# A transformer block's schedule: kept copy removed, deeper ring of probabilities, first stage and issue of transfers rearranged

### What does this kernel compute?

```python
x  = layernorm(hid) * g1 + b1
Q, K, V = x @ U @ V' (+ bias), for every head      # low rank, 48
scores = causal(Q @ K.T / 4);  attn = softmax(scores)
h  = hid + (attn @ V) @ out_U @ out_V + out_b
x2 = layernorm(h) * g2 + b2
a  = h + gelu(x2 @ fc1_U @ fc1_V + fc1_b) @ fc2_U @ fc2_V + fc2_b
x3 = layernorm(hid + a)
y  = fp8_round(bf16(x3) / s_in) @ fp8_round(kernel / s_k) * s_in * s_k + bias   # bf16
out = layernorm(x3 + y)
```

### Which lines change?

The kept copy goes: VectorE computes `h * rstd + y` from h itself, tile by tile. The ring of probabilities has 4 places of 512 columns where it had 2, and the scratch of dynamic transfers is set to 2 KB. The cast of the middle part moves from VectorE to ScalarE. The sends of the high part of the first half, and two of four stores, are issued by ScalarE's queue. The short vectors `columns` come as the first columns of `hidden`, not by a load of their own. The first normalization goes by pairs of tiles, where it went by four. All ranks and some durations of the scheduler have other values; a patience for GpSimd is new, and 400 ns more of `warm` work is asked for ahead of a `max` step.

```diff
+PROBS = 4
-    ring = 2 * BANK // CHUNKS[c][1]
+    ring = PROBS * BANK // CHUNKS[c][1]
-MAX_LEAD = (28.3, 12.4, 1136.9, -194.3)
-RANK_FIRST = -2333.7
-RANK_SCORES = (-2532.8, -1932.2, -1104.8, -798.1)
-RANK_VALUES = (-156.3, 2878.3, 6156.6, -883.0)
+MAX_LEAD = (296.4, 52.8, 761.2, -48.2)
+RANK_FIRST = 1665.7
+RANK_SCORES = (-4718.2, -1012.2, 1502.3, 2996.6)
+RANK_VALUES = (3122.2, 948.5, 5737.5, 4130.4)
...
-PATIENCE = {"pe": 1.6, "act": 83.3, "dve": 238.2}
+PATIENCE = {"pool": 345.5, "pe": 75.4, "act": 60.2, "dve": 254.3}
...
+WARM_MARGIN = 400
...
-        norm(1, group, hf, RANK_X1 - 5 if hf else -100, lambda t: [f"x{hf}"])
+        for pr in range(2 * hf, 2 * hf + 2):
+            norm(1, range(2 * pr, 2 * pr + 2), pr, RANK_X1 - 5 if hf else -100, lambda t: [f"x{hf}"])
...
-                step("qk.rest", a, "dve", 1230, rank, [("qk.hi", a)] + ([pending["qk.lo"][k - 3]] if k > 2 else []))
-                step("qk.lo", a, "pool", 1200, rank, [("qk.rest", a)])
+                step("qk.rest", a, "dve", 660, rank, [("qk.hi", a)] + ([pending["qk.lo"][k - 3]] if k > 2 else []))
+                step("qk.mid", a, "act", 500, rank, [("qk.rest", a)])
+                step("qk.lo", a, "pool", 1200, rank, [("qk.mid", a)])
...
-                    step("send", (hf, f, w, n), "sp", SEND_ISSUE * (3 - n), rank + RANK_SEND[hf], [(source, (hf, f, w))])
+                    step("send", (hf, f, w, n), "act" if (hf, n) == (0, 0) else "sp", SEND_ISSUE * (3 - n), rank + RANK_SEND[hf], [(source, (hf, f, w))])
...
-                n = int((gap - 100) / (56 if warm_at(free["pe"]) else 107))
+                n = int((gap - 100 + WARM_MARGIN * (entry[0] == "max")) / (56 if warm_at(free["pe"]) else 107))
...
-        probs = sb("probs", [P, 2 * HG * BANK])
-        x = sb("x", [P, T, D])
+        probs = sb("probs", [P, PROBS * HG * BANK])
+        x_in = sb("x", [P, COLS + T * D])
+        cols, x = x_in[:, 0:COLS], x_in[:, COLS:COLS + T * D].rearrange("p (t d) -> p t d", d=D)
...
-                eng.tensor_scalar(x2[:, in_buffer(t), :], h_sb[:, t, :], mv[3][:, t, 0:1], rstd[3][:, t:t + 1],
-                                  ALU.subtract, ALU.mult).then_inc(x2_ok, 1)
...
+            def qk_middle(hf, f, w):
+
+                k = th("qk.rest", hf, f, w)
+                need(act, qk_r, k)
+                act.activation(part_of(f, w, 1), qk_rest[:, (k - 1) % 2, :], ACT.Copy).then_inc(qk_mid, 1)
...
-                need(dve, qk_r, k)
-                dve.tensor_copy(part_of(f, w, 1), qk_rest[:, (k - 1) % 2, :]).then_inc(qk_mid, 1)
...
-                dve.tensor_tensor(h_sb[:, there, :].rearrange(flat), x2[:, here, :].rearrange(flat), yb[:, here, :].rearrange(flat), ALU.add).then_inc(ffn_sum, 1)
+                for t in pairs(c)[pr]:
+                    last = dve.scalar_tensor_tensor(out=h_sb[:, t, :], in0=h_sb[:, t, :], scalar=rstd[3][:, t:t + 1], in1=yb[:, in_buffer(t), :],
+                                                    op0=ALU.mult, op1=ALU.add)
+                last.then_inc(ffn_sum, 1)
...
-    nc = _bacc.Bacc("TRN2", target_bir_lowering=False, num_devices=NCORES)
+    nc = _bacc.Bacc("TRN2", target_bir_lowering=False, num_devices=NCORES, dynamic_dma_scratch_size=2048)
```

More of the change, by code:

```diff
@@ L44 @@
 FOLDS = ((0, 0), (1, 0), (0, 1), (1, 1), (2, 0), (2, 1))
+COLS = 4 * C + 4 + F
 FC_ROW = C * R_MLP + FF + F * R_MLP + D
@@ L122, in probs_used @@
     here = [x for x in before if CHUNKS[BLOCKS[x[0]][0]][1] == CHUNKS[c][1]]
-    ring = 2 * BANK // CHUNKS[c][1]
+    ring = PROBS * BANK // CHUNKS[c][1]
     return len(before) - ring + 1 if len(here) >= ring else len(before) - len(here)
-MAX_LEAD = (28.3, 12.4, 1136.9, -194.3)
-RANK_FIRST = -2333.7
-RANK_SCORES = (-2532.8, -1932.2, -1104.8, -798.1)
-RANK_VALUES = (-156.3, 2878.3, 6156.6, -883.0)
[L132 to L141, removed]
-PATIENCE = {"pe": 1.6, "act": 83.3, "dve": 238.2}
-POOL_ROUNDS, POOL_KEEPS = (0, 1, 2), (0, 1, 2, 3)
+MAX_LEAD = (296.4, 52.8, 761.2, -48.2)
+RANK_FIRST = 1665.7
+RANK_SCORES = (-4718.2, -1012.2, 1502.3, 2996.6)
+RANK_VALUES = (3122.2, 948.5, 5737.5, 4130.4)
+RANK_CHAIN, RANK_NORM = 1146.1, -707.4
+RANK_SEND = (845.0, -924.8)
+MLP_LATE = (-215.5, 3783.3, -906.5, -1848.8)
+MLP_LAG = (-1108.8, -14.4, 3046.7, -1507.8)
+MLP_STEP = 245.9
+RANK_QK = ((-764.8, 1073.2), (4273.0, 1847.1))
+RANK_V = (1829.5, 6692.4)
+RANK_FOLD = (1786.0, -6084.4)
+RANK_LOAD = -444.6
+RANK_X1, RANK_FOLD_O, RANK_FFN_W = -394.5, 4920.5, 6867.2
+PATIENCE = {"pool": 345.5, "pe": 75.4, "act": 60.2, "dve": 254.3}
+POOL_ROUNDS = (0, 1, 2)
 F2_PARTS = 8
@@ L156 @@
 DYN_TABLE = True
-PORT = {"dve": ("ln1_apply", "ln2_apply", "ln3_apply", "ln4_apply", "x2_keep", "quant", "ffn_w", "ffn_sum", "max_join", "quant_p"),
-        "pool": ("qk.lo", "add_biases", "residual", "quant_p", "x2_keep")}
+PORT = {"dve": ("ln1_apply", "ln2_apply", "ln3_apply", "ln4_apply", "quant", "ffn_w", "ffn_sum", "max_join", "quant_p"),
+        "pool": ("qk.lo", "add_biases", "residual", "quant_p")}
 HOPS = {("act", "pe"): 250, ("dve", "pe"): 215, ("pool", "pe"): 290, ("pe", "act"): 212, ("pe", "dve"): 250, ("pe", "pool"): 300}
[L160 to L163, removed]
+ARRIVE = {"x0": 6400, "q0": 8700, "k0": 10300, "q1": 12200, "k1": 14100, "v": 17900, "x1": 19000}
+TRANSFER = {"send": (250, 1900), "max_place": (100, 1900), "load": (0, 1900)}
+LATE_LOADS = {"row": 1540, "ffn": 770, "out": 1540, "fc": 4800}
+SEND_ISSUE = 645
 TILING = 97
+WARM_MARGIN = 400
 WINDOW, WARMS, COOLS = 3413, 0.8, 0.3
@@ L208, in schedule @@
                 k = len(pending["qk.hi"])
-                step("qk.rest", a, "dve", 1230, rank, [("qk.hi", a)] + ([pending["qk.lo"][k - 3]] if k > 2 else []))
-                step("qk.lo", a, "pool", 1200, rank, [("qk.rest", a)])
+                step("qk.rest", a, "dve", 660, rank, [("qk.hi", a)] + ([pending["qk.lo"][k - 3]] if k > 2 else []))
+                step("qk.mid", a, "act", 500, rank, [("qk.rest", a)])
+                step("qk.lo", a, "pool", 1200, rank, [("qk.mid", a)])
             for w in range(2):
-                for n, source in enumerate(("qk.hi", "qk.rest", "qk.lo")):
-                    step("send", (hf, f, w, n), "sp", SEND_ISSUE * (3 - n), rank + RANK_SEND[hf], [(source, (hf, f, w))])
+                for n, source in enumerate(("qk.hi", "qk.mid", "qk.lo")):
+                    step("send", (hf, f, w, n), "act" if (hf, n) == (0, 0) else "sp", SEND_ISSUE * (3 - n), rank + RANK_SEND[hf], [(source, (hf, f, w))])
                 info[("placed", (hf, f, w))] = ("dma", 0, 0, [("send", (hf, f, w, 2))], None)
@@ L249, in schedule @@
         step("max_rows.out", (b,), "act", 60 + 0.84 * w, early - RANK_CHAIN, [("max_rows", (b,))] + [("m_placed", (b - 2,))] * (b > 1))
-        step("max_place", (b,), "sp", 700, early - RANK_CHAIN, [("max_rows.out", (b,))])
+        step("max_place", (b,), "sp", 870 if w == BANK else 720, early - RANK_CHAIN, [("max_rows.out", (b,))])
         info[("m_placed", (b,))] = ("dma", 0, 0, [("max_place", (b,))], None)
@@ L290, in schedule @@
         step("residual", (c,), "pool", 640 * n, r + 2 * MLP_STEP, [("out_proj.out", (c, last))])
-        norm(2, ts, c, r + 2 * MLP_STEP, lambda t: [("out_proj.out", pair_of(t))], behind("ffn_sum", last_pair))
+        norm(2, ts, c, r + 2 * MLP_STEP, lambda t: [("out_proj.out", pair_of(t))], behind("x2_t", C - 1))
         for ch in range(C):
@@ L308, in schedule @@
         norm(3, ts, c, r + 14 * MLP_STEP, lambda t: [("fc2_v.out", pair_of(t))], behind("ffn_sum", last_pair))
-        for t in ts:
-            step("x2_keep", (t,), "pool" if c in POOL_KEEPS else "dve", 1300 if c in POOL_KEEPS else 330, r + 18 * MLP_STEP, [("ln3_pow", (c,))])
         for part in range(3):
@@ L323, in schedule @@
             step("ffn.out", (c, pr), "act", 140 + 215 * k, r + 18 * MLP_STEP, [("ffn", (c, pr))] + behind("ffn_sum", last_pair))
-            step("ffn_sum", (c, pr), "dve", 160 + 540 * k, r + 18 * MLP_STEP, [("ffn.out", (c, pr)), ("x2_keep", (pair[-1],))])
+            step("ffn_sum", (c, pr), "dve", 120 + 560 * k, r + 18 * MLP_STEP, [("ffn.out", (c, pr)), ("ln3_apply", (pair[-1],))])
         norm(4, ts, c, r + 19 * MLP_STEP, lambda t: [("ffn_sum", pair_of(t))])
-        step("store", (c,), "sp", 500, r + 20 * MLP_STEP, [("ln4_apply", (ts[-1],))])
+        step("store", (c,), "sp" if c in (0, NC - 1) else "act", 500, r + 20 * MLP_STEP, [("ln4_apply", (ts[-1],))])
     reader = {"qk": "qk.rest", "scores": "exp", "values": "out_copy"}
@@ L413, in schedule @@
             if gap > 300 and (("scores", (0, 0, 0)) not in done or not pending["out_norm"] and entry[0] != "out_norm"):
-                n = int((gap - 100) / (56 if warm_at(free["pe"]) else 107))
+                n = int((gap - 100 + WARM_MARGIN * (entry[0] == "max")) / (56 if warm_at(free["pe"]) else 107))
                 order.append(("warm", (len(order), n)))
                 keep(free["pe"], at - 100)
+                at += (WARM_MARGIN - 100) * (entry[0] == "max")
```

(84 more changed lines are left out.)

4 lines of the change are left out of this document (1 added, 3 removed).

### What does the profiler show before the change?

The page is one execution under the profiler, slowest core; times in us unless marked ns, Lnnn a source line. Parts: engine busy times, 40 slices in busy tenths (PEclk is TensorE's granted clock), DMA queues, the critical chain, the costliest instruction groups (busy, mean ns, idle before and its releaser), DMA issues.

```text
span 248.2 us, 6537 instructions; the slowest of 8 cores (244.9 to 248.2 us)
## 1 busy us (share of the span) xinstructions
PE 229.9 (93%) x2311; PEld 148.8 (60%) x2311; DVE 177.2 (71%) x574; ACT 136.4 (55%) x299; POOL 87.0 (35%) x153
## 2 busy tenths in 40 slices
PE   7799879999899999998999999989999999989970
PEld 7674556645444444484654454657777778878960
DVE  6333938998968788869858897896889900643794
ACT  0224300355366775755684741766788997876520
POOL 8573510227179400106001321086730300562731
PEclk9979979999999999999999999999999999999997
DMA  4994699047600050000000000000000020000002
GB/s 74 229 233 112 182 253 189 0 118 207 190 5 2 5 213 4 0 4 0 2 3 1 1 4 1 4 0 3 3 4 3 3 87 0 4 4 0 3 4 85
DMA packets 9409, 13.88 MB, mean 56 GB/s; under 512 B 1312, under 2 KB 7936, under 8 KB 9152
## 3 DMA queue, kind: packets, MB, share of 16 engines
q1 hardware_dynamic: 9232, 13.44, 21.1%
q10 hardware_dynamic: 144, 0.01, 0.1%
HBM read 6.01 MB, written 1.05 MB: 28 GB/s over the span
## 4 chain that ended last, share of the span: by engine, by line
PE 72%; DVE 9%; DMA 6%; SPq 6%; issue 4%; POOL 1%; ACT 0%; DVEq 0%; POOLq 0%
PE bank L1012 13%; PE bank L1033 12%; PE bank L1051 12%; SPq L701 6%; PE bank L1095 6%; PE bank L950 6%; PE bank L1101 5%; PE bank L1069 5%; DMA early_u<-q_fold 4%; PE bank L934 3%; PE bank L1036 2%; PE bank L986 2%; PE bank L997 2%; PE bank L1088 2%; DVE st L1174 1%
## 5 line engine op out<-in xcount | busy, mean ns | idle before, releaser
L863 ACT ACTIVATE probs<-bank 128x512 f32<-128x512 f32 (+3 forms) x172 | 82.2, 527 | 37.6 <-PE bank L1036 24.0
L1236 DVE CUSTOM_DVE_ANT_0 trash<-bank,mask 128x128 bf16<-128x128 f32 (+3 forms) x128 | 58.9, 485 | 12.9 <-PE bank L1012 12.4
L1033 PE MATMUL bank<-slots 112*128 112x128 bf16 (+3 forms) x400 | 54.9, 243 | 1.5 <-DMA slots<-m_rows 1.3
L1012 PE MATMUL bank<-slots 112*128 112x512 bf16 (+1 forms) x192 | 50.2, 330 | 3.7 <-DMA slots<-early_p 2.2
L1233 DVE TENSOR_REDUCE mx<-bank 128x1 f32<-128x512 f32 x64 | 44.0, 687 | 9.6 <-PE bank L1012 7.7
L1033 PEld LDWEIGHTS bank<-slots 112*128 112x128 bf16 x400 | 31.2, 97 | 24.9 <-ACT probs L863 13.4
L1051 PE MATMUL bank<-probs,vs 128*17 128x128 f32 (+3 forms) x800 | 39.6, 322 | 0.0
L1012 PEld LDWEIGHTS bank<-slots 112*128 112x128 bf16 x192 | 17.0, 98 | 22.2 <-issue 5.7
L804 POOL TENSOR_SCALAR m_part<-mx 128x4 bf16<-128x4 f32 (+2 forms) x16 | 4.0, 247 | 68.7 <-DVE mx L1244 54.5
L764 POOL TENSOR_TENSOR rstd<-var_eps,half_neg 128x1 f32<-128x1 f32 (+2 forms) x14 | 11.1, 790 | 45.1 <-DVE var_eps L1188 44.8
L934 PE MATMUL bank<-warm_zero 128*128 128x128 bf16 x323 | 24.6, 237 | 1.6 <-DVE bank L1128 1.6
(11 more groups left out here) (116 smaller groups left out, 322.6 us busy)
## 6 DMA issues: line engine op xcount, KB each, us to landing
slots<-early_p SPq DMA_DIRECT2D x48, 128.0 KB, 2.5
fc_w<-fc SPq DMA_DIRECT2D x1, 1280.0 KB, 6.8
x<-hidden SPq DMA_DIRECT2D x2, 512.0 KB, 11.9
early_u<-q_fold SPq DMA_DIRECT2D x2, 432.0 KB, 12.4
early_u<-k_fold SPq DMA_DIRECT2D x2, 432.0 KB, 13.1
early_u<-v_fold SPq DMA_DIRECT2D x1, 864.0 KB, 14.3
out<-early_x SPq DMA_DIRECT2D x1, 512.0 KB, 2.7
row<-rows SPq DMA_DIRECT2D x1, 385.0 KB, 3.6
```

The source lines that it names most:

```text
L863: act.activation(p[:, u * at_once:(u + 1) * at_once, lo:w], ps[:, :, lo:w], ACT.Exp, scale=SCALE).then_inc(exp_done, 1)
L1012: pe.matmul(dst[:, 0:k1 - k0], queries(slice(0, KM), g * HG + hh, i * P, P), keys(slice(0, KM), g * HG + hh, k0, k1 - k0), start=True, sto ...
L1033: last = pe.matmul(dst[:, k * w + lo:(k + 1) * w], keys(slice(0, KM), h, j * P, P), queries(slice(0, KM), h, q0 + lo, w - lo), start=True, ...
L1236: dve.tensor_tensor_reduce(trash[:, k % TRASH, 0:w], a[:, 0:w], mask[:, HALF - w:HALF], 1.0, 3.0 * NEG, ALU.add, ALU.max, dst).then_inc(ro ...
```

### What were the times without the change?

| what | before |
|---|---|
| median time, us | 252.7 |
| profiled execution's own time, us | 249.94 |
| its span on the slowest core, us | 248.2 |
| TensorE busy, us (share of the span) | 229.9 (93%) |
| VectorE busy | 177.2 (71%) |
| ScalarE busy | 136.4 (55%) |
| GpSimd busy | 87.0 (35%) |
| `warm` matmuls (L934), us, part of TensorE's | 24.6 |
| mean granted clock of the cores | 0.974 to 0.987 |

### What did the forecast say?

The prediction took TensorE to bound the kernel from 68 us on, and the placing of Q and K to hold the start before that. Its terms, 3 + 1 + 1 = 5 us, took 252.7 to 247.7 us, range 241 to 254.5.

### What happened to the run time?

Faster: a run takes 4.3% less time than it did.

The kernel after takes 239.75 us (239.11 to 240.09), where the kernel before, timed beside it, takes 252.41 us: a ratio of 0.957, 95% interval 0.946 to 0.968. Ratios go by fast executions alone, and two of these four of the kernel before (252.70 and 252.82 us), one of the four with only the start's order new (247.68 us) and three of the ten with the old order on the new operations (267.52 to 277.70 us) are left out of them, so a ratio is not always the quotient of the two medians beside it. By the medians the gain is 12.7 us, by the ratio 4.3% or 10.9 us.

The account below looks back on a forecast made before the run.

Parts of the forecast that it names:

- The new ranks: 0: Scheduler's order of steps: TensorE is full already, so new ranks close few gaps and open as many; 0, widest error.
- Issues on ScalarE: 3 us: Start, placing of Q and K: six of twelve issues leave the queue for ScalarE's, 4.2 us of queue, counted as 3 us.
- The cast: 1 us: Eight casts of 0.43 us leave VectorE, 3.4 us, partly at 58 to 68 us; ScalarE adds a hop, so 1 us.
- The ring: 1 us: Exponentials run ahead of products with values, but most idle time ahead of them waits for TensorE's scores; 1 us.
- The kept copy: 0: GpSimd loses 11.3 us of kept copies, but that engine has much room, so 0.

### Why was the prediction right, and which step of it missed?

The direction was right; the size was too small, 5 us forecast and 12.7 measured by the medians (10.9 by the ratio 0.957), with the time 1.25 us under the low end of the range. And the direction came out for another reason than the one given: the new operations and the ring, which were to bring all 5 us, brought 1.5 us by themselves, and the order, which was to bring nothing, brought the rest. That part was luck.

**Main cause.** The order in which the engines take their steps. With the order of the kernel after on the operations of the kernel before (only the kept copy gone and the ring deepened, which that order needs) the kernel took 241.6 us, where the kernel after took 239.75 and the kernel before, timed beside it, 251.74: a ratio of 0.9605. With the order of the kernel before on the operations of the kernel after it took 250.88 us, a ratio of 0.994. The start has the larger part. With nothing changed but the order up to the splitting of the fourth block's maxima it took 244.74 us, 2.8% or 7.2 us less than the kernel before beside it (251.91 us). The order behind that point, with the ring of 4 and without the kept copy, gave 1.1% or 2.8 us (248.81 us).

**What the start's order does.** Read from the traces: the second half's Q and K are made from 32.3 to 41.4 us, no longer from 48.2 to 57.5. Up to 45 us VectorE was idle for 20.1 us before (24.98 busy of 45.10) and for 16.0 after (29.06), and TensorE ran `warm` matmuls there. The sends of the second half are then all issued by 53.1 us and no longer hold up the second placing of maxima (a small transfer that gates the next block's scores), which goes from 66.4 to 57.3 us; 3.5 of these 9.1 us are its wait in the queue, and in the other 5.6 us its maxima were ready earlier. The granted clock goes with the order as well: from 22 to 42 us it is 0.91 on core 3 in the three kernels with the old start (before, the old order on the new operations, only the later order new) and 1.00 in the five with the new one. In the kernel before this is 3.4 us at half clock, so at most 1.7 us of the gain (an estimate, as if TensorE had set the pace all that time). Which of these moves makes the 7.2 us was not run by itself; the run changed the whole order of that stretch, its filler too.

**"The new ranks: 0".** This is the step that failed: the order, with the ring that it needs and without the kept copy, gave 10.1 us (241.6 us against 251.74). The argument was that TensorE is full, busy 28.49 of 30 us, and can't be ordered better. A busy TensorE here isn't a TensorE at its peak: filler counts as busy (24.6 us in the whole span), and the ends of matmuls are modelled. And the stretch looked at was the wrong one: from 22 to 33 us the table by stage had VectorE busy only 7.53 of 11 us.

**"Issues on ScalarE: 3 us".** The queue was rightly seen to be full, but its value was wrong. The first product from the slots did come earlier, at 29.6 us where it was 32.6 on that core and 28.0 for 30.4 in the median of eight. But with the 12 issues back on SyncE it came at 27.1 us, and the kernel took 240.49 us, no different from 239.75. All new operations together, with the ring, were worth 1.5 us (0.6%) under the old order. The first placing of maxima didn't gain from it: it is 1.3 us later in the median of eight (0.7 us earlier on that core), and the products of the second half now stand ahead of it. The error was to let a step that was ended last by a transfer stand for the stage behind it. The Trainium skill ("DMA: Bandwidth & Descriptors", section "Anatomy of one DMA — SWDGE (gpsimd) path") gives about 50 ns for the sequencer's dispatch of one transfer, on GpSimd's path. That is another path than the one here: each of the 24 issues in a row on SyncE took 15.41 / 24 = 0.64 us, and this measured price is the one to count with.

**"The cast: 1 us".** Not run by itself. It lies inside those 1.5 us, and the new order reached its 241.6 us with the cast still on VectorE. Of the eight casts only the last, at 59.0 us, lies in the stretch from 58 to 68 us that the forecast pointed at.

**"The ring: 1 us".** It was taken as room for the old order, and there it gave little: the exponentials' 4.4 us of waits for products with values were gone under the old order with the new operations, but the kernel's lead grew by only 0.3 us behind the first chunk. What it is needed for is the new later order. In the last two chunks the new order has exponentials up to 13 key steps (128 keys each) ahead of the products with values, where the order of before has at most 6 and a ring of 2 holds 8. With a ring of 2 under the same ranks the kernel took 248.67 us, and the exponentials waited 6.4 us for products with values, which they never do in the kernel after. How much of these 8.9 us is the room and how much the later order made anew stays open, but the ring's share is no necessary price: with a ring of 2, the new start and the old later order the kernel took 244.74 us, 5.0 us more than the kernel after. What the later order and the ring give together, over the order and ring of before, is the 2.8 us above.

**"The kept copy: 0".** GpSimd's 11.3 us went, and what this gave by itself was not run. But the copy held a buffer: with it the new order can't be run, as the second normalization of the second chunk had to wait for the last reader of the copy. Its worth is in what it allows.

### What carries over to other kernels?

When a change moves a static order, look ahead of the full stage for the stretch in which engines are idle or run filler. Here VectorE was idle for 20 us of the first 45, beside filler on TensorE, and a new order of that stretch gave 7.2 us where all new operations gave 1.5. Look in each issuing queue for a small transfer that gates a stage and stands behind a batch that nothing needs yet. A busy share that counts filler is no proof that an order can't gain: with the new order of the start TensorE's share stayed at 93%. And measure a lead by finished work, such as the nth exponential: a step that the new order has moved to an earlier place shows a lead that isn't there.

### What was not expected of the hardware?

Where the eight cores stand differs within one execution from the first loads on. The first product from the slots began between 29.0 and 33.0 us in the kernel before, and between 27.9 and 29.6 us in the kernel after. A step's gain of 1 to 3 us at the start, read on one core of each kernel, is within that spread.
